# Two groups of batches in the first mixture of experts, beside routing and the first scan

**Profile.** One profiled execution on the slowest core, in us unless ns is written; L12 is line 12 of the kernel. 1 busy time (PEld: TensorE's weight loads), 2 busy tenths in 40 slices (PEclk: granted clock), 3 DMA queues, 4 the chain that ended last, 5 costly groups with the idle time before them and its releaser, 6 DMA issues.

```text
span 501.9 us, 8979 instructions
## 1 busy us (share of the span) xinstructions
PE 378.9 (75%) x3196; PEld 264.1 (53%) x3196; DVE 318.2 (63%) x760; ACT 206.6 (41%) x476; POOL 250.0 (50%) x230
## 2 busy tenths in 40 slices
PE   1269889999996878511989999998001599798997
PEld 1237667677674655311456666665001266474755
DVE  5988768777766864385433343433279898979541
ACT  4014535454454345311222333333041577767552
POOL 5857696576958283273947222100581755512300
PEclk9979999999999797755798999999755599899999
DMA  7577672644828100223272221210210100000000
GB/s 245 186 243 251 213 228 99 212 135 161 277 83 245 48 23 0 64 84 88 81 242 64 64 59 48 65 44 31 74 51 13 42 0 15 10 0 22 0 24 21
DMA packets 39386, 48.34 MB, mean 96 GB/s; under 512 B 3024, under 2 KB 31568, under 8 KB 39216
## 3 DMA queue, kind: packets, MB, share of 16 engines
q1 hardware_dynamic: 37472, 42.66, 26.3%
q0 software_dynamic: 1872, 5.11, 3.9%
HBM read 34.26 MB, written 13.50 MB: 95 GB/s over the span
## 4 chain that ended last, share of the span: by engine, by line
PE 55%; DVE 26%; DMA 5%; ACT 4%; issue 4%; POOL 4%; SPq 1%; ACTq 0%; DVEq 0%
PE act_b L1534 6%; DVE nmx L1087 5%; PE dve_b L1886 5%; PE dve_b L1534 3%; PE turn_b L1534 3%; DVE work L1069 3%; PE act_b L1589 3%; PE act_b L1591 2%; PE act_b L1608 2%; PE turn_b L1807 2%; PE act_b L1818 2%; PE act_b L1820 2%; PE act_b L1819 2%; PE act_b L1797 2%; PE dve_b L1563 2%
## 5 line engine op out<-in xcount | busy, mean ns | idle before, releaser
L1087 DVE TENSOR_REDUCE nmx<-dve_b 128x2 bf16<-128x512 f32 (+1 forms) x96 | 59.8, 678 | 4.2 <-PE dve_b L1564 4.0
L787 ACT ACTIVATE probs<-act_b 128x512 f32<-128x512 f32 x96 | 50.7, 603 | 10.2 <-PE act_b L1593 10.0
L585 POOL TENSOR_TENSOR we<-stage,we 128x1024 f16<-128x1024 f32 x24 | 53.2, 2215 | 2.0
L1563 PE MATMUL dve_b<-region 128*128 128x128 f16 (+1 forms) x256 | 38.0, 258 | 14.0 <-DMA region<-stack_rows 11.3
L675 POOL DMA_INDIRECT vcols<-token_rows,index x23 | 22.3, 971 | 51.2 <-DVE probs L1335 42.0
L729 POOL TENSOR_TENSOR we<-we 128x512 f32<-128x512 f32 (+1 forms) x18 | 19.3, 1080 | 43.3 <-ACT we L969 43.3
L1339 DVE TENSOR_TENSOR probs<-turn_b,probs 128x512 f16<-128x512 f32 x23 | 15.9, 692 | 38.0 <-ACT probs L893 38.0
L1591 PE MATMUL act_b<-nmR,pick 128*128 128x256 bf16 (+1 forms) x256 | 38.2, 253 | 0.0
L1589 PE MATMUL act_b<-region 128*128 128x256 f16 (+1 forms) x128 | 37.7, 336 | 0.4 <-ACT probs L787 0.4
L1534 PE MATMUL act_b<-region,we 128*128 128x512 f16 (+1 forms) x180 | 36.0, 348 | 1.7 <-ACT we L969 0.9
L1335 DVE SCALAR_TENSOR_TENSOR probs<-dve_b,probs 128x512 f32<-128x512 f32 x23 | 15.9, 691 | 31.2 <-PE dve_b L1799 31.2
(11 more groups left out here) (251 smaller groups left out, 1012.9 us busy)
## 6 DMA issues: line engine op xcount, KB each, us to landing
stage<-in_weights SPq DMA_DIRECT2D x24, 512.0 KB, 5.1
stack_rows<-misc SPq DMA_DIRECT2D x8, 512.0 KB, 3.2
stack_rows<-misc SPq DMA_DIRECT2D x16, 256.0 KB, 3.7
region<-stack_rows SPq DMA_DIRECT2D x16, 256.0 KB, 3.2
region<-stack_rows SPq DMA_DIRECT2D x32, 128.0 KB, 3.7
stage<-in_weights SPq DMA_DIRECT2D x8, 384.0 KB, 4.1
expert_rows<-probs SPq DMA_DIRECT2D x23, 128.0 KB, 2.2
region<-in_weights SPq DMA_DIRECT2D x1, 1152.0 KB, 6.0
```

What stands on the lines that cost most here:

```text
L585: pool.tensor_tensor(low, s, high, ALU.subtract).then_inc(w_ready, 1)
L787: act.activation(probs[:, k % 6, :], act_b(name)[:], ACT.Exp, scale=SCORE_DOWN).then_inc(act_used.sem, 1)
L1087: dve.tensor_reduce(nmx[h][:, t, h0:h0 + nh], dve_b(name)[:].rearrange("p (h n) -> p h n", h=nh), X, ALU.max, negate=True).then_inc(dve_us ...
L1563: pe.matmul(bank[:, i, :], qbd_[:, hp, ab, t * P:(t + 1) * P], kst_[:, hp, 0:keys], start=(i == 0), stop=False, skip_group_check=True)
```

**Timings so far.**

| stretch, us | what runs | TensorE busy | TensorE clock | VectorE busy | GpSimd busy |
|---|---|---|---|---|---|
| 0 to 200 | attention instances | 155.44 of 200 | 0.95 | 146.88 | 136.46 |
| 200 to 214 | last outputs, projection | 7.64 of 14 | 0.73 | 5.52 | 3.14 |
| 250 to 300 | blocks, beside splits | 47.94 of 50 | 0.97 | 17.24 | 21.09 |
| 356 to 375 | results gathered, batch 0 normed | 1.09 of 19 | 0.51 | 11.72 | 14.97 |
| 375 to 400 | scan of batch 0 | 7.89 of 25 | 0.50 | 22.44 | 12.72 |
| 400 to 425 | second mixture and scan | 24.63 of 25 | 0.98 | 22.20 | 13.37 |

**Computes.**

```python
# x, ctx: (4, 256, 256) f32; 16 heads of 16; 8 experts, top 2
def reference(x, ctx_2048, ...):
    x = x + _L0_xattn_ref(_layernorm(x), ctx, ctx)        # causal attention over ctx
    x = x + _L0_ffn_ref(_layernorm(x), Wq, Wk, Wv, Wo, ...)
        # x + (causal self attention of rmsnorm(x)) @ Wo.T, then
        # x + first mixture: y = Wd[e] @ (silu(Wg[e] h) * (Wu[e] h)), softmax over the top 2, INTER 512
    x = x + _L1_xattn_ref(4, 256, 256, w, u, _layernorm(x), ctx)
        # a scan over the 256 tokens for each channel (keys: x, values: ctx):
        # no = max(o, u + k); y = (e^(o-no) p + e^(u+k-no) v) / (e^(o-no) q + e^(u+k-no)); p, q, o updated
    x = x + _L1_ffn_ref(_layernorm(x), gate_w, w1, w2, w3, ws1, ws2, ws3)
        # second mixture: 8 experts of hidden size 128 with sigmoid scores of the top 2, and a shared one
    return x
```

**Change tried.** The token choices are sorted in two groups of two batches, each with its own table of 15 blocks (8 full ones and up to 7 for rounding up), so that there are 30 blocks. The first group's table is made while the last instance is still in its attention, and its blocks start when the last instance's outputs are turned. Projection, normalisation, routing and ranking of the last batches run between the blocks 0 to 11, with the second table. The last four parts of the experts' weights are split before the first gather, which were two before and two after the last rows. The results of batches 0 and 1 are gathered during the blocks (from 21 on), and batch 0's norm, keys, scan, turned rows and router logits, and batch 1's first key exponents, run between the blocks 18 to 29. The second mixture of batch 0 then follows the last block. The parts of the second mixture's weights are split at gathers 10 to 16, not 3 to 8. The results of batches 2 and 3 are gathered behind the last block. Some buffers move to make room.

```diff
-BLOCKS = 2 * NTOK // P + EXPERTS - 1
-EXPERT_BLOCKS = NTOK // P
-PICKS = 2 * BATCH * TT
-INDEX_GROUPS = [(0, 4), (4, BLOCKS)]
+GROUPS = 2
+GROUP_BATCHES = BATCH // GROUPS
+GROUP_TOK = NTOK // GROUPS
+GROUP_BLOCKS = 2 * GROUP_TOK // P + EXPERTS - 1
+BLOCKS = GROUPS * GROUP_BLOCKS
+EXPERT_BLOCKS = GROUP_TOK // P
+PICKS = 2 * GROUP_BATCHES * TT
+INDEX_PARTS = [(0, 4), (4, GROUP_BLOCKS), (GROUP_BLOCKS, BLOCKS)]
...
+    dve += [f"rk{w - 1}", f"wo{w}0", f"wo{w}1", "ix0", "ix1"]
+    act_mid = {1: [f"x2{w}"], 4: [f"x2{LAST}"]}
+    dve_mid = {0: [f"wo{LAST}0", f"wo{LAST}1"], 2: [f"lg{w}"], 4: [f"rk{w}"], 6: [f"lg{LAST}"], 7: [f"rk{LAST}"], 10: ["ix2"],
+               20: ["kT00"], 23: ["yT00", "kT01"], 26: ["yT01"], 27: ["kT10"], 28: ["x40"], 29: ["gl0"]}
...
+            load_to(E_UNITS)
+            store_rows(LAST - 1)
             for k in range(BLOCKS):
                 sp.wait_ge(act_used.sem, act_used.at(f"Y{k}"))
                 sp.dma_start(y_d[k * P:(k + 1) * P, :], yM[k % 2]).then_inc(y_stored[k % 2], 16)
-                if k == 0:
...
             def gather(k):
-                part = next(i for i, (k0, k1) in enumerate(INDEX_GROUPS) if k < k1)
+                part = next(i for i, (k0, k1) in enumerate(INDEX_PARTS) if k < k1)
                 pool.wait_ge(dve_used.sem, dve_used.at(f"ix{part}"))
                 if k == 0:
-                    pool.wait_ge(rows_stored.sem, rows_stored.at(INST - 1))
+                    pool.wait_ge(act_filled.sem, act_filled.at(f"o{LAST}1"))
+                if k in (0, GROUP_BLOCKS):
+                    pool.wait_ge(rows_stored.sem, rows_stored.at(LAST if k else BATCH + GROUP_BATCHES - 1))
                 if k >= 3:
                     pool.wait_ge(turn_filled.sem, turn_filled.at(f"X{k - 3}"))
-                pool.indirect_dma_start(xg[k % 3], None, rows_d[:], bass.IndirectOffsetOnAxis(index[:, k:k + 1], 0)).then_inc(gathered[k % 3], 16)
-            for k in range(3):
-                gather(k)
-            for k in range(3, BLOCKS):
-                if E_UNITS + k - 3 < len(UNITS):
-                    split(E_UNITS + k - 3)
-                gather(k)
-            for i in range(2):
-                pool.wait_ge(y_stored[i], 16 * ((BLOCKS + 1 - i) // 2))
-            pool.wait_ge(yrow_ready, 1)
+                pool.indirect_dma_start(xg[k % 3], None, rows_d[0:GROUP_TOK if k < GROUP_BLOCKS else NTOK, :], bass.IndirectOffsetOnAxis(index[:, k:k + 1], 0)).then_inc(gathered[k % 3], 16)
+            def results_stored(g):
+                n = (g + 1) * GROUP_BLOCKS
+                for i in range(2):
+                    pool.wait_ge(y_stored[i], 16 * ((n + 1 - i) // 2))
+                pool.wait_ge(yrow_ready, g + 1)
             def gather_results(b):
                 for t in range(TT):
                     for k in range(2):
-                        pool.indirect_dma_start(backs[b].gy[:, t, k, :], None, y_d[:], bass.IndirectOffsetOnAxis(yrow[:, b, k, t:t + 1], 0))\
+                        pool.indirect_dma_start(backs[b].gy[:, t, k, :], None, y_d[0:(GROUP_BLOCKS if b < GROUP_BATCHES else BLOCKS) * P, :], bass.IndirectOffsetOnAxis(yrow[:, b, k, t:t + 1], 0))\
                             .then_inc(y_gathered[b] if b or t else first_gathered, 16)
             def back_root(name):
@@ -697,16 +705,24 @@
                 pool.wait_ge(back_var.sem, back_var.at(name))
                 pool.tensor_tensor(krstd[:, i], kvar[:, i], halves[:, 0, :], ALU.pow).then_inc(back_rstd.sem, 1)
-            def third_rows(b):
-                pool.wait_ge(y_gathered[b], 64)
...
+            w = LAST - 1
+            for u in range(unit, unit + 3):
+                split(u)
+            base(w)
+            split(unit + 3)
+            unit += 4
+            second_root(w)
+            for k in range(3):
+                gather(k)
+            lower_rows(w)
+            for k in range(3, BLOCKS):
+                gather(k)
+                if k == 4:
+                    base(LAST)
+                if k == 5:
+                    second_root(LAST)
+                if k == 7:
+                    lower_rows(LAST)
+                if k in (10, 11, 12, 14, 15, 16):
+                    split(unit)
+                    unit += 1
+                if k == 21:
+                    results_stored(0)
+                    gather_results(0)
+                if k == 23:
+                    back_root("ln30")
+                    gather_results(1)
+                if k == 25:
+                    third_rows(1)
+                if k == 27:
+                    key_root(1)
+                    key_shift(1)
+            assert unit == len(UNITS)
+            back_root("ln40")
+            results_stored(1)
+            gather_results(2)
+            for i in range(3):
+                back_product(0, 0, i)
+                if i < TT:
+                    weighted_rows(2, i)
+                else:
+                    summed_rows(2)
+            back_product(0, 1, 0)
+            back_product(0, 1, 1)
+            key_root(2)
+            key_shift(2)
+            back_product(0, 1, 2)
+            gather_results(3)
+            back_root("ln41")
+            third_rows(3)
...
+            for k in range(BLOCKS + 1):
+                if k:
+                    hidden_high(k - 1)
+                if k < BLOCKS:
+                    silu(k)
+                if k == 0:
+                    square(LAST)
+                if k == 1:
+                    turned_rows(LAST - 1)
+                if k == 3:
+                    upper_rows(LAST)
+                if k == 4:
+                    turned_rows(LAST)
+                if k == 21:
+                    wkv_exponentials(0, 0)
+                if k == 24:
+                    wkv_exponentials(0, 1)
+                if k:
+                    expert_rows(k - 1)
+                if k == 3:
+                    gap_exponential(LAST - 1)
+                if k == 7:
+                    gap_exponential(LAST)
+                if k == 23:
+                    key_stats(1)
+                if k == 25:
+                    key_values(1)
+                if k == 28:
+                    back_turned(0)
...
+            def table_rows(g):
+                b0, b1 = g * GROUP_BATCHES, (g + 1) * GROUP_BATCHES
+                dve.wait_ge(dve_used.sem, dve_used.at(f"rk{BATCH + b1 - 1}"))
...
+            table_rows(0)
+            blocks_of(0)
+            blocks_of(1)
             second_sum(w)
+            experts_of(0)
+            tokens_of(0)
+            tokens_of(1)
...
+            turned(0)
+            turned(1)
+            for k in range(BLOCKS + 1):
+                if k:
+                    hidden_low(k - 1)
+                if k < BLOCKS:
+                    hidden(k)
+                if k + 2 < BLOCKS:
+                    turned(k + 2)
+                if k == 0:
+                    second_sum(LAST)
+                if k == 1:
+                    mean_squares(LAST)
+                if k == 2:
+                    scaled_rows(LAST)
+                    router(LAST - 1)
+                if k == 4:
+                    places_of(LAST - 1)
+                if k == 5:
+                    weights_of(LAST - 1)
+                if k == 6:
+                    router(LAST)
+                if k == 7:
+                    places_of(LAST)
+                if k == 8:
+                    table_rows(1)
+                if k == 9:
+                    blocks_of(2)
+                    experts_of(1)
+                if k == 10:
+                    tokens_of(2)
+                if k == 11:
+                    weights_of(LAST)
+                if k == 18:
+                    third_rows(0)
+                    wkv_norm(0)
+                if k == 19:
+                    first_keys()
+                if k == 20:
+                    wkv_exponents(0, 0)
+                if k == 21:
+                    wkv_scan(0, 0)
+                    wkv_out(0, 0)
+                if k == 22:
+                    wkv_quotient(0, 0)
+                if k == 23:
+                    third_sum(0, 0)
+                    wkv_exponents(0, 1)
+                if k == 24:
+                    wkv_scan(0, 1)
+                    wkv_out(0, 1)
+                if k == 25:
+                    wkv_quotient(0, 1)
+                if k == 26:
+                    third_sum(0, 1)
+                    last_stats(0)
+                if k == 27:
+                    last_rows(0)
+                    wkv_exponents(1, 0)
+                if k == 28:
+                    turned_low(0)
+                if k == 29:
+                    back_logits(0)
...
+            row_tokens(0)
+            row_tokens(1)
...
+                if k < EXPERTS:
+                    pe.wait_ge(w_ready, A_UNITS + 3 * (k + 1))
+                if k < BLOCKS:
+                    gate_up(act_b, f"G{k}", k, 0, regs[k])
+                    gate_up(dve_b, f"U{k}", k, E0, regs[k])
+                    if k + 1 < BLOCKS:
```

(153 more changed lines are left out.)

388 lines of the change are left out of this document (177 added, 211 removed).

**Forecast.** TensorE was taken to bound the kernel nearly everywhere except in two gaps. Gains of 69 us, less 32, 7, 9 and 3, gave 18 us, so 485 us, range 472 to 498.

**Outcome.** Faster: a run takes 1.6% less time than it did.

The kernel took 495.91 us (median of 4 runs, 493.09 to 498.45) against 502.65 us before: a ratio of 0.9839, 95% interval 0.9801 to 0.9878. That is 8.1 us less by the ratio; 17.8 us less was forecast.

The account below looks back on a forecast made before the run.

Parts of the forecast that it names:

- the sign: Whole kernel: faster than before, at chance 0.88, against 0.04 for the same and 0.08 for slower.
- the ledger of the loop: Block loop: pays 32 us for extra blocks, 7 us for inserted TensorE work and 9 us for VectorE delays.
- the tail: Behind the last block: gathers of batches 2 and 3 run ahead of GpSimd's products for batch 0, costing 3 us.
- the gaps: Before the first expert block and before the second mixture: filling both gains about 29 and 40 us.
- the gap between the last block and the second mixture: Batch 0's scan, keys and logits move into the block loop; second mixture starts some 3 us behind, gaining about 40 us.
- seven more blocks: Block loop: two groups round up separately, 30 blocks for 23 at 4.56 us each, costing 32 us.
- 7 us of inserted TensorE work: Between blocks on TensorE: projection, row turns, router, ranks and key transposes cost an estimated 7 us.
- 9 us of stalls: Block loop: long in-order VectorE pieces (places, tables, exponents, scans) delay the hidden product TensorE needs, estimated 9 us.
- the way to a slower kernel: Block loop: engines wait for each other, 6 us a block over 30, kernel about 512 us; slower has chance 0.08.
- the start of the blocks: First gap: the first group's table needs only two batches, so blocks start near 209, about 29 us gained.

**Why the forecast had the sign and the ledger of the loop right, and the size wrong.**

The main cause of the outcome: the change takes 24.7 + 42.9 = 67.6 us out of two gaps, pays 47.4 us of it for a longer block loop, and loses another 14.8 us in the tail behind the last block (from the first gate product of the second mixture to the last sum). The largest part of that is VectorE's scan of batch 1, which now starts 5.9 us behind the first gate product and not 0.8 us ahead of it. With most of this scan left out (done for one token of 256), the tail fell from 117.4 to 108.4 us and the ratio to the kernel before from 0.9839 to 0.9655; 7.3 of these 9.0 us lie ahead of batch 1's logits, the other 1.7 in batch 2's second mixture, where a stretch ran at half clock in the kernel after (six products took 2.53 us, 1.46 without the scan) that no run ties to the scan. With the same left out of the kernel before, its tail went from 102.6 to 101.9 us only.

**Right: the gaps.** The forecast put 40 us on the gap between the last block and the second mixture; it was 42.9. The first gate product starts 0.35 us behind the last block's rows.

**Right: the loop.** Forecast were 32 us for seven more blocks at 4.56 us, 7 us of inserted TensorE work and 9 us of stalls; the loop grew by 47.4 us. The parts hold too: TensorE's busy time in the loop grew by 39.2 us (32 + 7 forecast) and its idle time by 8.2 (9 forecast). The loop before and after (stretch, its length, busy us of TensorE, its weight loads, VectorE, ScalarE and GpSimd, the clock, the DMA share and GB/s):

```profile
237.60:352.88 115.28, 110.39 (x736) 70.73 (x736) 41.20 (x73) 36.32 (x69) 38.39 (x38) 0.96 0.26 77
```

```profile
212.91:375.63 162.72, 149.60 (x1068) 97.90 (x1068) 101.85 (x230) 65.64 (x121) 66.28 (x69) 0.97 0.30 86
```

TensorE's waits in the loop after the change show the stalls as they were described: VectorE works through a long inserted piece before it gets to the hidden rows' low part. Before the change this wait was 1.6 us, once.

```profile
PE act_b L1956 <- DVE probs L1416: 11.1, 8, 2.6
```

That the loop would run at 6 us a block over all 30, the way to a slower kernel, did not come about: it took 162.7 / 30 = 5.4 us a block, and 4.56 between inserted pieces.

**Off by 4 us: the start of the blocks.** They were forecast to start at 209 "once the gather lands" and started at 212.91. The index was ready on VectorE at 205.45, but GpSimd split the last expert part first (204.17 to 208.44) and issued the first gather at 209.31. With that split, and the root that follows it, put behind the gathers, the first block was turned at 209.02, as forecast, but the second then waited for VectorE and the third was turned only 1 us earlier than in the kernel after. So the split explains the late start, and the start was worth less than its 4 us. The forecast put no price on the split, which goes ahead of the gathers; it is 1.05 + 1.05 + 2.12 us of the queue from which the gathers are issued.

**Wrong: the tail, 3 us forecast and 14.8 us measured.** This is the step that failed: the forecast took the second mixture of batch 0 as a piece that moves up whole, and put only 3 us on it, for the gathers behind the last block; it had no term for what VectorE had done ahead in the old gap. In the old place VectorE had 43 us beside an almost idle TensorE for it: it came to batch 0's mixture with both halves of batch 1's exponents ahead, and started batch 1's scan before the first gate product. Now it comes late. VectorE's timeline, kernel before (first gate product at 396.09), the product with which batch 1's first scan begins:

```profile
395.33 0.68 DVE L1401 TENSOR_TENSOR we<-we,misc 128x512 f32<-128x512 f32 x1
```

Kernel after (first gate product at 375.98): the exponents of the second half, whose buffer is free only when the last block is through, then the same scan from its product to its quotient, and later batch 2's exponents:

```profile
379.31 0.69 DVE L1461 TENSOR_TENSOR_SCAN we<-const,turn_b 128x256 f32<-128x256 f32 x1
...
381.89 0.69 DVE L1476 TENSOR_TENSOR stages<-stages,misc 128x512 f32<-128x512 f32 x1
...
388.67 0.48 DVE L1494 TENSOR_TENSOR stages<-stages 128x256 f32<-128x256 f32 x1
...
407.69 0.68 DVE L1461 TENSOR_TENSOR_SCAN stages<-const,turn_b 128x256 f32<-128x256 f32 x1 [5.36 <-issue]
```

The scan starts 5.9 us after the first gate product; before, it started 0.8 us ahead of it. TensorE waits 3.3 us for its rows, and its next twelve products run at half the clock (2.76 us for six, 1.46 at full clock). Batch 2's keys, whose gathers can only be made behind the last block, are turned 31.3 us after the first gate product in place of 13.7; VectorE stands idle for 5.36 us before them.

**Not the cause: the gathers as such.** This was the first theory after the result, since all eight gathers of batches 2 and 3 now run in the tail. With them left out altogether the stretch to batch 1's logits stayed at 40.9 us (41.95) and the tail at 114.4 us (117.4), with 1.7 of these 3.0 us in batch 2's second mixture, whose clock then stayed up; batch 2's keys came no sooner (31.9 us after the first gate product). TensorE's wait for GpSimd's product fell from 2.6 to 1.0 us and that for VectorE's scan rose from 3.3 to 6.3 us. Moving batch 3's gathers forward gave 2.0 us.

**Not the cause: single waits in the order of the queues.** The largest wait, 4.9 us for batch 1's rows, stands behind a root on GpSimd that is taken at 411.19 although its variance was there at 402.3. Four gathers lie before it, the first of them and the root in GpSimd's timeline of the kernel after:

```profile
406.15 1.08 POOL L699 DMA_INDIRECT we<-expert_rows,yrow  x1 [0.17 <-issue]
...
411.19 0.74 POOL L706 TENSOR_TENSOR krstd<-kvar,const 128x2 f32<-128x2 f32 x1
```

Taking the root first left a tail of 119.9 us; making these rows first on every engine cut the wait to 0.4 us and brought 4.5 us of waiting for the next gates, at an unchanged ratio (0.9802, and 0.9803 without that edit). The Trainium skill, "PSUM — Partial Sum Buffer", section "Engine vs sequencer instructions", says that the queues of ScalarE, VectorE and GpSimd are strictly first in, first out; these rows agree with it.

**What stays open.** Of the 14.8 us, 9.0 went with the scan's work, which had cost 0.7 us before the change; 1.7 of them are the clock in batch 2's second mixture. Issuing batch 2's keys 6 us earlier, with batch 3's gathers moved forward too, gave 3.0 us, of which the gathers' move alone gives 2.0. No run took the scan and one of these away together, so how they overlap, and what the other 6 us consist of, stays open. That the scan would cost nothing if its second half's buffer were free before the last block was not tried: the late start is read from the timelines, and what the runs show is that the scan's work is in the way after the change and was not before.

**What to carry to other kernels.**

When work is pulled out of a gap into a busy loop, ask what the engine that filled the gap had done ahead there: here VectorE had used the 43 us of the gap to get as far as batch 1's scan, and with the gap it lost that lead (0.8 us ahead of the first gate product, then 5.9 us behind it). Price such a stage by the engine that holds it up (here VectorE, with batch 1's scan), not by the one that was idle in the gap. And when one wait is taken away in a chain of in-order queues, look at the next mark of the trace and not only at the wait: here 4.4 us of waiting left and 4.5 us came back one stage on.

**What was not expected of the hardware.**

The same loop code took 158.4 to 163.8 us in profiled executions that differ in the granted clock. Two kernels with the same block loop, by stretches of 10 us around the second routing (columns as before, clock third from the end), first the kernel after, then the one with batch 1's root first:

```profile
252.00:262.00 10.00, 6.09 (x46) 3.62 (x44) 9.76 (x19) 4.36 (x7) 6.92 (x6) 0.99 0.28 81
262.00:272.00 10.00, 10.00 (x59) 6.61 (x60) 6.42 (x16) 3.16 (x6) 2.89 (x4) 0.84 0.37 81
```

```profile
252.00:262.00 10.00, 7.39 (x61) 5.28 (x60) 9.16 (x23) 4.76 (x8) 7.45 (x7) 1.00 0.33 83
262.00:272.00 10.00, 8.52 (x67) 5.41 (x65) 7.78 (x15) 2.64 (x5) 4.31 (x5) 1.00 0.43 120
```

In the first, TensorE worked 6.09 of 10 us and then part of the next stretch at the lower level of 1.2 GHz (0.84 on average); in the second it worked 7.39 us and kept 2.4 GHz. From 320 to 340 it was 0.91 in the first and 1.00 in the second. The loops took 162.7 and 158.4 us. So a stall of a few us in such a loop costs more than its length in some executions and not in others, and for edits worth 2 us the marks of a trace have to be read with the clock beside them.

VectorE's work is drawn out while GpSimd works on SBUF. From the timeline of the kernel after, VectorE and GpSimd together:

```profile
390.77 1.65 POOL L718 TENSOR_TENSOR xres<-xres,we 128x512 f32<-128x512 f32 x1
391.73 1.24 DVE L1485 TENSOR_TENSOR we<-we 128x512 f32<-128x512 f32 x1
392.50 1.59 POOL L720 TENSOR_TENSOR xres<-xres,we 128x512 f32<-128x512 f32 x1
393.00 1.64 DVE L1487 TENSOR_TENSOR we<-we 128x512 f32<-128x512 f32 x1
...
420.69 0.69 DVE L1487 TENSOR_TENSOR stages<-stages 128x512 f32<-128x512 f32 x1
```

The same sum takes 0.69 us alone and 1.64 us beside GpSimd's sum of batch 2, which itself takes 1.59 us here and 1.27 in the kernel before. The Trainium skill, "SBUF — State Buffer", section "Who interferes with whom", says that a VectorE instruction with two SBUF inputs contends with a GpSimd instruction that reads SBUF, and calls the port pair that the two engines share an exclusive lock; these rows agree, since VectorE's second sum, which starts 0.5 us after GpSimd's, ends 0.55 us behind it (394.64 and 394.09), most of its undisturbed length later. So what is moved to GpSimd in the tail is not free for VectorE.
